# Top experts and slots from unscaled logits, the bias chain ahead of the first head product, and new orders in a two-stage attention and expert kernel

### What is the reference?

```python
# attention: across the heads of ONE token (8 heads, no mixing of tokens)
q, k, v = x @ Wq, x @ Wk, x @ Wv            # x is layernormed
attn1 = softmax(q1 @ k1.T / 16**0.25) @ v;  attn2 = softmax(q2 @ k2.T / 16**0.25) @ v
a = attn1 - lam * attn2                     # lam from lambda_q1, k1, q2, k2
a = a * rsqrt(mean(a*a) + 1e-8) * ln_w + ln_b
x = x + (a * (1 - LAMBDA_INIT)) @ Wo

# experts: top 2 of 8, at most 1024 tokens each, in order of the tokens
xf = layernorm(x)
weights, idx = top_k(softmax(xf @ w_gate), 2)
pos = (cumsum(one_hot(idx)) * one_hot(idx)).sum(-1) - 1      # slot in the expert's table
out = sum over the two of weight * (silu(h_a) * h_g) @ c_proj,  h = xf @ c_fc   # where pos < 1024
x = x + out
```

### Which lines change?

**The gate.** The eight largest are taken from the sum of logits, unscaled, into eight more columns of the same tile; indices come from there too. The largest is subtracted from the logits and from the two largest, all ten numbers are scaled by LN2's root, and ACT takes the exponent of ten: the last two are the numerators of the weights. The maximum (L1065) goes. The limit is applied to the two selected slots instead of all eight, with a limit worked out from the index; the push and the conversion are one operation. `g_hot` moves from PSUM to SBUF.

```diff
-LN2_LATER = 4
+LN2_LATER = 5
-        LAG_MAX = 19
+        LAG_MAX = 20
...
+            def gate_top(g):
                 past(dve, gboth_ready, g)
+                for j in range(n):
+                    last = nc.vector.max(g_both[gb][:, j, NEXP:], g_both[gb][:, j, 0:NEXP])
+                last.then_inc(gtop_ready, 1)
+
+            def gate_subtract(g):
+                past(dve, gtop_ready, g)
+                nc.vector.tensor_tensor(g_sub[gb][:, 0:n, :], g_both[gb][:, 0:n, 0:NEXP + 2],
+                                        g_both[gb][:, 0:n, NEXP:NEXP + 1].to_broadcast([P, n, NEXP + 2]), ALU.subtract).then_inc(gsub_ready, 1)
+
+            def gate_scale(g):
+                past(dve, gsub_ready, g)
                 past(dve, rstd_ready, LAST[g] + LN2_LATER)
+                past(dve, gexp_done, g, 2)
+                nc.vector.tensor_tensor(g_ln[gb][:, 0:n, :], g_sub[gb][:, 0:n, :],
+                                        rstd[:, u:u + n].unsqueeze(2).to_broadcast([P, n, NEXP + 2]), ALU.mult).then_inc(gln_ready, 1)
...
+            def slot_limits(g):
+                past(dve, gidx_ready, g)
+                nc.vector.tensor_scalar(g_limit[gb][:, 0:n, :], g_idx[gb][:, 0:n, 0:2], float(CAP), float(CAP), ALU.mult, ALU.add).then_inc(limits_ready, 1)
+            def slot_over(g):
+                past(dve, slotf_ready, g)
+                past(dve, limits_ready, g)
+                nc.vector.tensor_tensor(g_over[gb][:, 0:n, :], g_slotf[gb][:, 0:n, :], g_limit[gb][:, 0:n, :], ALU.is_ge).then_inc(over_ready, 1)
+            def slot_integer(g):
+                past(dve, over_ready, g)
+                nc.vector.scalar_tensor_tensor(out=g_slot[g % SLOT_BUFS][:, 0:n, :], in0=g_over[gb][:, 0:n, :], scalar=OUT_OF_TABLE,
+                                               in1=g_slotf[gb][:, 0:n, :], op0=ALU.mult, op1=ALU.add).then_inc(slot_ready, 1)
```

```diff
+            def scale_norm():
+                pool.wait_ge(w_loaded, W_LOADS)
+                pool.tensor_scalar(lnwb_s[:, :], lnwb[:, :], 1.0 - LAMBDA_INIT, None, ALU.mult).then_inc(lnwb_ready, 1)
...
             def step(i):
-                if live(i - 11):
-                    scatter(i - 11)
+                if i == 0:
+                    scale_norm()
+                    bias_split()
                 if 0 <= i < LAST_V:
                     head_products(pool, i)
-                if i == 0:
-                    bias_split()
+                if live(i - 9):
+                    scatter(i - 9)
```

More of the change, by code:

```diff
@@ L203, in build_block @@
         gboth_ready = sem("gboth_ready")
[L204 to L205 removed]
+        over_ready, sel_ready, slotf_ready, slot_ready = (
+            sem(n) for n in "over_ready sel_ready slotf_ready slot_ready".split())
         scattered = [sem(f"scattered{r}") for r in range(ROWS)]
@@ L386, in _ @@
                                      pattern=[[1, P]], channel_multiplier=-1))
-            for i, (t, step, base) in enumerate(((eiota, 1, 0), (elimit, CAP, CAP))):
+            for t, step, base in ((eiota, 1, 0),):
                 chain(pool.iota(t[:, :], pattern=[[step, NEXP]], base=base, channel_multiplier=0,
@@ L883, in step @@
                     v_means()
+                if live(i - 8):
+                    out_project(i - 8)
+                if live(i - 6):
+                    sum_heads(i - 6)
+                if live(i - 3):
+                    project_v(i - 3)
+                if closes(i - 10):
+                    positions(group_of(i - 10))
+                if live(i - 1):
+                    project_qk(i - 1)
+                if i == 1:
+                    transpose_wo()
+                if i == 2:
+                    fold_gate()
+                if i == 3:
+                    bias_row()
+                if live(i - 6):
+                    mean_squares(i - 6)
             run_tiles(step)
```

261 lines of the change are left out of this document (106 added, 155 removed).

### Where does the old version spend its time?

The page is one execution under the profiler, slowest core; times in us unless marked ns, Lnnn a source line. Parts: engine busy times, 40 slices in busy tenths (PEclk is TensorE's granted clock), DMA queues, the critical chain, the costliest instruction groups (busy, mean ns, idle before and its releaser), DMA issues. The chain is left out here.

```text
span 692.0 us, 13005 instructions
## 1 busy us (share of the span) xinstructions
PE 645.4 (93%) x3714; PEld 519.0 (75%) x3714; DVE 530.6 (77%) x1193; ACT 487.3 (70%) x1693; POOL 515.7 (75%) x302
## 2 busy tenths in 40 slices
PE   8789999999999999999999997189999999999990
PEld 5467777777777777777777775088898898889880
DVE  4999999999999999999999998314455446465430
ACT  2558998889888988988898898525555455465440
POOL 4456679998898899899889988745567576676553
PEclk9989999999999999999999999689999999999996
DMA  7991112223123222211201101133555664764442
GB/s 200 345 361 40 31 64 101 70 79 109 63 79 108 74 74 103 84 51 37 63 2 32 32 1 32 32 95 108 85 132 116 123 145 78 160 138 68 69 53 31
DMA packets 57838, 63.46 MB, mean 92 GB/s; under 512 B 7449, under 2 KB 53630, under 8 KB 57776
## 3 DMA queue, kind: packets, MB, share of 16 engines
q1 hardware_dynamic: 42416, 45.66, 20.6%
q0 software_dynamic: 15360, 17.08, 14.3%
HBM read 27.57 MB, written 43.78 MB: 103 GB/s over the span
## 5 line engine op out<-in xcount | busy, mean ns | idle before, releaser
L237 POOL TENSOR_TENSOR v_prod<-w_att,v_sb 128x2048 f32<-128x2048 f32 x62 | 233.0, 3758 | 45.2 <-DVE w_att L1040 43.6
L436 POOL DMA_INDIRECT slot_table<-rows,g_slot x128 | 129.1, 1009 | 32.2 <-issue 30.7
L470 POOL DMA_INDIRECT out_dram<-y_sb,e_tok x64 | 99.7, 1558 | 64.6 <-ACT y_sb L703 49.9
L1000 DVE TENSOR_TENSOR qk_prod<-bank_qk,k_sb 128x2048 f32<-128x2048 f32 x64 | 146.1, 2283 | 1.9 <-ACT k_sb L517 1.9
L1007 DVE TENSOR_REDUCE bank_s<-qk_prod 128x128 f32<-128x2048 f32 x64 | 146.4, 2287 | 0.0
L816 PEld LDWEIGHTS bank_a<-ident,v_prod 128*128 128x128 f32 x1024 | 117.0, 142 | 37.8 <-issue 30.7
L816 PE MATMUL bank_a<-ident,v_prod 128*128 128x128 f32 x1024 | 124.0, 275 | 4.7 <-POOL v_prod L237 4.7
L793 PE MATMUL bank_qk<-wqkv,xT 128*128 128x512 f32 x256 | 120.8, 594 | 3.4 <-DVE qk_prod L1000 3.3
L804 PE MATMUL bank_v<-wqkv,xT 128*128 128x265 f32 x256 | 70.2, 397 | 0.0
L793 PEld LDWEIGHTS bank_qk<-wqkv,xT 128*128 128x128 f32 x256 | 43.7, 190 | 34.9 <-issue 34.5
L694 ACT CAST h_hi<-hidden 128x512 fp32r<-128x512 f32 x48 | 29.9, 622 | 56.2 <-DVE hidden L1248 56.2
(11 more groups left out here) (182 smaller groups left out, 1447.3 us busy)
## 6 DMA issues: line engine op xcount, KB each, us to landing
slot_table<-fill SPq DMA_DIRECT2D x8, 1056.0 KB, 13.0
xe<-slot_table SPq DMA_DIRECT2D x16, 528.0 KB, 3.8
out_dram<-x_ring SPq DMA_DIRECT2D x16, 512.0 KB, 3.0
x_ring<-in_L_attn_x_dram SPq DMA_DIRECT2D x15, 512.0 KB, 3.6
w<-in_L_ffn_c_fc_dram SPq DMA_DIRECT2D x8, 768.0 KB, 5.4
w<-in_L_ffn_c_proj_dram SPq DMA_DIRECT2D x8, 384.0 KB, 5.9
slot_table<-rows,g_slot POOLq DMA_INDIRECT x128, 2.5
out_dram<-fill SPq DMA_DIRECT2D x1, 1024.0 KB, 12.9
```

The lines of the kernel that those rows point to most:

```text
L237: eng.tensor_tensor(v_prod[b][:, :, :].rearrange("p m (n e) -> p m n e", n=H), w_att[b][:, :, :].rearrange("p n m -> p m n").unsqueeze(3). ...
L436: pool.indirect_dma_start(out=table, out_offset=bass.IndirectOffsetOnAxis(ap=g_slot[g % SLOT_BUFS][:, j, k:k + 1], axis=0), in_=rows[:, r, ...
L470: pool.indirect_dma_start(out=out, out_offset=bass.IndirectOffsetOnAxis(ap=e_tok[n % 2][:, k:k + 1], axis=0), in_=y_sb[n % 2][:, k, :], in ...
L1000: nc.vector.tensor_tensor(qk_prod[b][:, :].rearrange("p (n m f) -> p n m f", n=H, m=H), q4, k4, ALU.mult).then_inc(qk_multiplied, 1)
```

### What were the times without the change?

| | us |
|---|---|
| median of the 3 runs (lowest to highest) | 691.68 (690.68 to 693.82) |
| the profiled execution, its whole time | 693.75 |
| span of its profile | 692.0 |
| PE busy in the span | 645.4 (93%) |
| DVE busy | 530.6 (77%) |
| POOL busy | 515.7 (75%) |
| ACT busy | 487.3 (70%) |

### Faster or slower?

Faster: a run takes 1.1% less time than it did.

The changed kernel takes **684.84 us** (median of 4 runs, 684.03 to 685.35), beside 692.58 for the kernel before on the same chip: ratio 0.9892, 95% interval 0.9875 to 0.9908, 7.7 us less. A second measurement gave 684.85 and 0.9890 (0.9873 to 0.9907). The forecast was 681.6, the range 678.0 to 687.8. The profiled execution took 684.03, its span is 682.2. It is the lowest of its runs, while the profiled one of before (693.75) stood near the top of its own; so the two traces differ by 9.8 us and the medians by 7.7. The table sets out the 9.8 by the places that the prediction named.

A forecast was written before the change was run, and what follows sets the result against it. PE and DVE were taken as full mid-loop, POOL nearly, with slack at both ends. Gains 6.8 + 0 + 0.7 + 2.6 = 10.1 took 693.75 to 683.65; less 2.07 to the median, 681.6 us, range 678.0 to 687.8.

The forecast's parts named there:

- a smaller gain: Rival: the start saves only its lower bound of 3 us, or DVE doesn't draw ahead; 685.5 us, chance 0.20.
- Start: Loop start: bias row split before POOL's first head product, tile 7's QK projection at 43.5 against 50.26; gain 6.8 us.
- Middle: Middle of the loop: PE's group stays 25.38 us and hides DVE's saving of about 0.25 us; gain 0.
- From PE's last QK projection to POOL's last product: Late loop: 9.0 us becomes 8.3, as DVE has drawn ahead; gain 0.7 us.
- the distance of 4.8: DVE's product about 4.8 us behind PE's QK projection, not 8.84, held by normalisation waiting for ACT's reciprocal.
- The 3.5 behind it: From DVE's product of tile 63 to POOL's last head product: 2.2 product, 1.2 small operations, 0.15 to POOL.
- End: Behind POOL's last head product: 24 scatters instead of 26, at 1.28 us each; gain 2.6 us.
- the 3.3 us of hold-up: Final scatters: 3.3 us lost beyond their usual pitch, 1.6 in one beside DVE's own head product; all kept.
- The 2.07: Whole kernel: the profiled execution, 693.75 us, lay 2.07 above the runs' median, 691.68; taken off to reach 681.6.
- The port rival: Loop middle: the new subtraction falls into POOL's head product once a group; up to 47 us, so 728, chance 0.02.
- POOL waits for slots: Rival, each group: slots come 2.0 us later than placed and POOL waits 1.4 us; 3.3 slower, 695.0, chance 0.05.
- PE's gap of 2.7 us: Loop start: PE's predicted gap before its first sum over heads, counted for the smaller gain but shorter than 3.72 us.

The follow-up runs named there:

- the repeat: The changed kernel itself measured and profiled again, nothing altered: 684.85 us, ratio 0.9890 to the kernel before.
- The bias chain alone: Kernel before, with only the bias row's preparation moved forward and its split ahead of POOL's first head product: 686.56 us, ratio 0.9921.
- the added load: Changed kernel plus eight small unused DVE copies per group of tiles, behind the maxima: 690.61 us, ratio 0.9980.
- the run with the scatters put back: Changed kernel with scatters of the tile eleven back ahead of the head product, so 26 follow the last product, not 24: 687.55 us, ratio 0.9932.
- the run with the weights in PSUM: Changed kernel with the weights of the last two tiles, whose head products DVE makes, in PSUM instead of SBUF: 682.46 us, ratio 0.9852.
- the old gate and orders: Kernel before with the bias row's preparation forward and scatters nine tiles back behind the head product, gate and orders unchanged: 713.45 us, ratio 1.0301.

### Why was the prediction right?

It forecast faster by over 0.5%, and the ratio is 0.989; the time lies in the range, 3.2 us above the forecast. It lies outside the forecast's own 678.5 to 684.5 and nearer to the rival of a smaller gain (685.5), though what that rival rested on, a start that saves 3 us or a DVE that doesn't draw ahead, did not happen: that the time fell inside the range owes something to luck. By its steps:

*Start: 6.8 forecast, 7.27 in the traces.* In the repeat it was 6.68. The mechanism was right: split over before the first product, products within 0.7 us of their times, clock 1.00 in both traces. The bias chain alone gives 6.54 of it. The last step of the sum doesn't add up as written: a product of tile 2 over at 40.1, a sum of 1.74 and a projection of 0.90 make 42.7, not 43.5. In the trace the product is over 0.7 us earlier, at 39.39, and PE, which has work of its own, takes it only 0.96 us later; these two nearly make up for each other, so that the 6.8 came so near is in part luck.

*Middle: 0 forecast, 0.12.* PE's group stays at 25.37 to 25.38 without a wait. The 0.25 us that DVE was said to gain fit the 0.24 that it had to spare under the added load.

*From PE's last QK projection to POOL's last product: a gain of 0.7 forecast, a loss of 0.4 measured.* This is the term that was mis-sized. The step that failed is the distance of 4.8, "what stops it is the normalisation". DVE did draw ahead, from 8.84 to 5.9 at tile 63 (403.51 less 397.60), but what stops it is the sum of the exponents, which waits for ACT one place sooner in the step. It holds DVE at 5.34 once a group; tile 63 stands at another place of its group, where the distance is 0.4 to 0.6 us longer all through the middle. With that sum moved the least distance was 5.16, still not 4.8, and what holds it there is open. The 3.5 behind it were right: 403.51 to 407.02.

*End: 2.6 forecast, 2.68 measured*, and 2.7 in the run with the scatters put back. That the 3.3 us of hold-up would stay was right too, and the run with the weights in PSUM shows what they are.

*Sum: 10.1 forecast, 9.7 in the traces, 7.7 by the medians.* The 3.2 us between forecast and result are 0.4 of this sum, 2.07 by which the prediction moved from the profiled execution to the median, and 0.8 by which the changed kernel's profiled execution lies below its own. The 2.07 is the step to learn from, and it is two things. Some 0.9 of it is that the median of three runs, 691.68, was low: with a fourth it was 692.58, and in 39 later runs between 692.40 and 692.62. The other 1.2 is how far the profiled execution stood above its fellows. That distance is at least in part a cost of PE's lower clock: of those 39 runs of the kernel before, 16 had a mean granted clock of 0.974 or 0.975, with a median of 693.7 us, and all ten runs above 693 us are among them; the other 23, at 0.977 to 0.979, have a median of 692.25. The profiled execution had 0.974, and in it the sum after the wait of 3.72 us took 3.68. The changed kernel's nine runs (result and repeat) all have 0.978 or more. So of what made the profiled execution long, up to 1.2 us was counted twice, once in the 6.8 and once in the 2.07. That it is the start where the clock differs is argued from the one trace of before; no second execution of it was profiled.

*The rivals.* The port rival's mechanism is shown. Its price, 47 us, took the whole product; placed 2 us into it, the subtraction cost 30 us in all. "POOL waits for slots" was priced at 3.3 us slower than the kernel before; where it did happen, with the old gate and orders, it was 20.8 slower (713.45 beside 692.62), since the wait, once there, moves the product onto DVE's normalisation. The prediction took the two as separate cases, and in that run they are one. For the smaller gain it set PE's gap of 2.7 us against that of 3.72 and called it the shorter: the gap was 2.3 to 2.6, and in three of ten executions the clock fell all the same.

### What carries over to other kernels?

Work at the head of a pipeline that is needed late but stands in a queue between two products is worth more than an operation saved in the steady state: one reordering gave three quarters of the gain here. An operation with both inputs in SBUF on VectorE has a place in time beside GpSimd's long ones, and a wait on either engine can move it off that place; where a small tile can lie in PSUM instead, it was free of that here, for the product and the scatters. And take the base from many runs: where executions vary by 4 us, the median of three was 0.9 us off, and the one profiled stood 1.2 us to the other side.

### What did the runs show of the hardware that was not expected?

A GpSimd scatter is held up by a VectorE product whose two inputs lie in SBUF: in eleven profiled kernels 22 scatters took 2.05 to 2.97 us instead of 0.97, and each ended 0.84 to 0.88 us after the product. Beside the same product with one input in PSUM they took 0.97 to 1.14 (three kernels, none longer). A 128x40 subtraction that meets GpSimd's 3.75 us product takes 1.79 us for 0.19, in 11 of 11 cases, and ends within 0.1 us of it. And whether PE's clock falls after about 2.5 us without matmuls differs from one execution to the next: in ten profiled executions with this start the same sum, after a wait of 2.33 to 2.63 us, took 1.97 us in seven, and 2.44 (granted clock 0.77), 2.66 (0.53) and 3.38 (0.50) in one each. The length of the wait doesn't tell which: the longest, 2.63, went with 1.97 and the shortest, 2.33, with 2.66. With matmuls in the gap it took 1.97, in the one execution profiled.
